# Expert units whole in one step, six in a row, in a decoder's software pipeline

## What was changed

The table of steps is written out slot group by slot group in `ORDER`, with the step in which each enters. It has 116 steps. The A and B slots of groups 0, 1 and 2 enter in steps 0 to 23 without a gap; then five rounds of 12 steps follow with A of one group, E of the group three before, and B; then E of groups 5, 6 and 7.

An expert unit can now lie whole in one step (`True`): gates 0 to 3, then values 0 to 3 behind them, output products 0 and 1 at the end of the step and 2 and 3 in the next. In the five rounds the six units of a group lie in steps 7 to 12 of the round, and A slots are at their values in steps 3 to 6 of it. A few units of groups 0 and 1 stay split over two steps. The transposed and the plain input are loaded separately, and `acc` and `xd` have two buffers, by group.

```diff
-POSITIONS = [("A", b, 0) for b in range(NB)] + [("B", b, 0) for b in range(NB)] + [("E", b, 2) for b in range(NB)]
-STEPS = len(POSITIONS)
-LAST = NG + 2
-TAIL = 10
...
-def expert_step(i, p):
-
-    t = STEPS * (i - 1) + p - 1
-    n, r = divmod(t, STEPS)
-    return (n, r) if 0 <= n < NG else (None, 1)
...
+ORDER = [("A", 0, 0), ("B", 0, 4), ("A", 1, 8), ("B", 1, 12), ("A", 2, 16), ("B", 2, 20)] + \
+    [(st, n, 24 + 12 * at + late) for at in range(5) for st, n, late in (("A", 3 + at, 0), ("E", at, 4), ("B", 3 + at, 8))] + \
+    [("E", 5, 84), ("E", 6, 93), ("E", 7, 102)]
+IN = {(st, n): t for st, n, t in ORDER}
+T_END = IN["E", NG - 1] + 14
+
+
+def expert_units():
+
+    gates, values = {}, {}
+    for n, units in enumerate(UNITS):
+        for unit, (t, in_one) in enumerate(units):
+            gates[t], values[t if in_one else t + 1] = (n, unit), (n, unit)
+    return gates, values
+
+
+FULLS = [[(31 + 12 * at + unit, True) for unit in range(6)] for at in range(5)]
+UNITS = [[(13, False), (15, True), (16, True), (17, True), (18, True), (19, False)],
+         [(21, False), (23, True), (24, True), (25, True), (26, True), (27, False)]] + FULLS + \
+    [[(89, True), (90, True), (91, True), (92, True), (93, True), (94, True)]]
...
-        xd = sb("xd", [128, NB, 128])
+        xd = sb("xd", [128, 2, NB, 128])
...
-        acc = sb("acc", [128, NB, 128])
+        acc = sb("acc", [128, 2, NB, 128])
...
+                gates, vals, rest = GATES.get(t), VALUES.get(t), VALUES.get(t - 1)
+                alone, joined = (None, vals) if gates else (vals, None)
                 if g: scores_split(g)
-                expert_products(i, p, 0)
+                expert_gate(gates, 0)
+                expert_value(alone, 0)
                 if v: values(v)
-                expert_products(i, p, 1)
+                expert_gate(gates, 1)
+                expert_value(alone, 1)
                 if g: scores(g, 0)
                 if v: back_oT(v)
                 if h: queries_T(h, g)
-                misc_product(i, p, 0)
-                if gates: expert_products(i, p, 2)
-                else: expert_out_product(expert_out(i, p, 0))
+                misc_product(t, 0)
+                expert_gate(gates, 2)
+                expert_out_product(alone, 0)
                 if f: front_xT(f, g, h)
                 if early: back_yT(v)
                 if v: back_pcs(v)
-                if gates: expert_products(i, p, 3)
-                else: expert_products(i, p, 2)
+                expert_gate(gates, 3)
+                expert_value(alone, 2)
                 if h: scores_T(h, 0)
                 if f: front_proj(f)
                 if early: back_out(v)
                 if v: back_pcs_T(v)
-                if gates: expert_out_product(expert_out(i, p, 0))
-                else: expert_products(i, p, 3)
+                expert_out_product(rest, 2)
+                expert_value(alone, 3)
+                expert_value(joined, 0)
                 if g: scores(g, 1)
                 if v: back_kv(v)
-                misc_product(i, p, 1)
-                expert_out_product(expert_out(i, p, 1))
+                misc_product(t, 1)
+                expert_value(joined, 1)
+                expert_out_product(rest, 3)
+                expert_out_product(alone, 1)
                 if v: back_lin(v)
+                expert_value(joined, 2)
                 if h: scores_T(h, 1)
                 if v and not early: back_yT(v)
-                misc_product(i, p, 2)
+                expert_out_product(joined, 0)
+                expert_value(joined, 3)
+                misc_product(t, 2)
                 if v and not early: back_out(v)
+                expert_out_product(joined, 1)
```

More of the change, by code:

```diff
@@ L49, in reach @@
     eng.wait_ge(sem, value)
[L52 to L75, removed]
@@ new lines, with misc_products @@
+GATES, VALUES = expert_units()
+X = [units[0][0] for units in UNITS]
+Y = [units[-1][0] + (2 if units[-1][1] else 3) for units in UNITS]
+W = [IN["E", n] + 7 for n in range(NG)]
+XT = [(11, 2), (19, 2)] + [(X[n] - 3, 2) for n in range(2, NG - 1)] + [(87, 0)]
+def misc_products():
+    misc = {}
+    for n in range(NG):
+        x, y, w = X[n], Y[n], W[n]
+        for place, entry in ((XT[n], ("xT", 0, n)), ((x - 1, 2 if n == NG - 1 else 0), ("router", 0, n)),
+                             ((y + 1, 1), ("agent", 1, n)), ((y + 1, 2), ("agent", 2, n)),
+                             ((y + 2, 0), ("agent", 3, n)), ((y + 2, 1), ("agent", 4, n)),
+                             ((y + 3, 0), ("agent", 5, n)), ((y + 3, 1), ("agent", 6, n)), ((y + 3, 2), ("agent", 7, n)),
+                             ((y + 4, 1), ("agent", 8, n)), ((y + 5, 0), ("agent", 9, n)),
+                             ((y + 5, 1), ("agent", 10, n)), ((y + 5, 2), ("agent", 11, n)),
+                             ((w + 3, 0), ("fp8 xT", 0, n)), ((w + 3, 2), ("fp8 product", 0, n))):
+            assert place not in misc
+            misc[place] = entry
+    return misc
@@ L94, in program, with slots, slot_at @@
+MISC = misc_products()
+def slots():
+    found = {}
+    for st, n, t in ORDER:
+        for b in range(NB):
+            found[t + b] = (st, b, n, len(found), len(found) % 12)
+    return found
+SLOT_AT = slots()
+SLOTS = list(SLOT_AT.values())
+END = {(st, n): k for st, b, n, k, u in SLOTS if b == NB - 1}
+def slot_at(t):
+    return SLOT_AT.get(t)
 def program(step):
-    for i, p in PROGRAM:
-        step(i, p)
+    for t in range(T_END):
+        step(t)
 def bank_uses():
     uses = []
-    for i, p in PROGRAM:
-        g, h = (slot_at(i, p - lag) for lag in (1, 2))
+    for t in range(T_END):
+        g, h = slot_at(t - 1), slot_at(t - 2)
@@ L105, in bank_uses @@
         for half in range(2):
             uses += [("S", g, 2 * half), ("S", g, 2 * half + 1)] if g else []
-            uses += [("X",) + x for x in (misc_at(i, p, 0),) if x and half == 0]
-            uses += [("X",) + x for x in (misc_at(i, p, 1),) if x and half == 1]
+            uses += [("X",) + MISC[t, half]] if (t, half) in MISC else []
             uses += [("T", h, 2 * half), ("T", h, 2 * half + 1)] if h else []
-        uses += [("X",) + x for x in (misc_at(i, p, 2),) if x]
+        uses += [("X",) + MISC[t, 2]] if (t, 2) in MISC else []
@@ L398, in _ @@
             load_ctxB(0)
-            load_x(1)
             sp.wait_ge(s_ffn_split, 4)
             sp.dma_start(wtmp, v1_d.rearrange("e d f -> d e f")).then_inc(s_wtmp, 16)
[L404 to L412, removed]
+            for t in range(T_END):
+                for n in range(NG):
+                    if n and t == IN["A", n - 1] + 4: load_x_T(n)
+                    if n and t == IN["A", n - 1] + 7: load_x(n)
+                    if n and t == IN["B", n - 1] + 4: load_ctxB(n)
+                    if t == (IN["E", n - 1] + 5 if n else IN["E", 0] - 8): load_E(n)
+                    if t == W[n] + 7: store(n)
+            for n in range(NG):
+                if W[n] + 7 >= T_END: store(n)
             sp.wait_ge(s_yout_free, 16 * (NG + 1))
@@ L638, in expert_out_product, with expert_gate @@
                 last.then_inc(s_y2, 1)
-            def expert_products(i, p, x):
-                n, r = expert_step(i, p)
-                if n is None:
+            def expert_gate(unit, x):
+                if unit is None:
                     return
-                c = 4 * (r // 2) + x
+                n, c = unit[0], 4 * unit[1] + x
                 e, q, m = CH[c]
-                gate = r % 2 == 0
-                if gate and c == 0:
+                if c == 0:
                     pe.wait_ge(s_gT_ev, 2 * n + 2)
@@ L650, in expert_products @@
                     pe.wait_ge(s_gTl, n + 1)
-                if x < 2 and gate:
+                if x < 2:
                     reach(pe, s_h, n * NC + c - 1)
-                elif x < 2:
+                else:
+                    pe.wait_ge(s_gelu, n * NC + c - 1)
+                bank, fs = (pA, pB)[x % 2], slice(128 * q, 128 * q + m)
+                pe.matmul(bank[0:m, :], w1h[:, e, fs], gTh[:, n % 2], start=True, stop=False)
+                pe.matmul(bank[0:m, :], w1h[:, e, fs], gTl[:, n % 2], start=False, stop=False)
@@ L654, in expert_products, with expert_value @@
+                pe.matmul(bank[0:m, :], w1l[:, e, fs], gTh[:, n % 2], start=False, stop=True).then_inc(s_gate, 1)
+            def expert_value(unit, x):
+                if unit is None:
+                    return
+                n, c = unit[0], 4 * unit[1] + x
+                e, q, m = CH[c]
+                if x < 2:
                     pe.wait_ge(s_gelu, n * NC + c + 3)
-                elif gate:
-                    pe.wait_ge(s_gelu, n * NC + c - 1)
                 else:
                     pe.wait_ge(s_h, n * NC + c - 1)
-                bank, hi, lo = (pA, pB)[x % 2], w1h if gate else v1h, w1l if gate else v1l
@@ L660, in expert_products @@
[L660 to L664, removed]
```

(111 more changed lines are left out.)

150 lines of the change are left out of this document (60 added, 90 removed).

## The program it belongs to

```python
x = _layernorm(x + attn0(x))        # 16 heads, causal; plus a linear path over two segments of 64  -> "A"
x = _layernorm(x + xattn0(x, ctx))  # 16 heads over 120 context tokens, with biases                 -> "B"
x = _layernorm(x + moe(x))          # 8 experts of width 352, the best 2 of 8 by a router           -> experts
x = _layernorm(x + agent_attn(x))   # one agent column per sequence                                 -> "agent"
x = _layernorm(x + xattn1(x, ctx))  # 16 heads over the same context                                -> "E"
x = _layernorm(x + fp8_linear(x))   # rows scaled and rounded to fp8, one 128x128 product           -> "fp8"

# moe: every expert is computed for every token
h = gelu(xt @ w1[e]) * (xt @ v1[e])          # per expert e: 128 -> 352
y = h @ w2[e]                                # 352 -> 128
out = sum over the top 2 of expert_weights * y + bias
```

## The kernel as it stood

| | |
|---|---|
| median of 3 runs | 1660.32 us (1650.9 to 1661.17) |
| profiled execution, its own time | 1655.71 us |
| its span in the trace | 1653.9 us |
| mean granted TensorE clock | 0.888 |
| TensorE busy | 1333.9 us (81%) |
| VectorE busy | 1050.6 us (64%) |
| ScalarE busy | 779.4 us (47%) |
| GpSimd busy | 671.7 us (41%) |
| L635, expert output products on TensorE | 217.4 us |
| L545, values on TensorE | 118.3 us |
| L1202, maxima of the scores on VectorE | 192 in all, two for each slot |

### One profiled run, no edit

One profiled execution on the slowest core, in us unless ns is written; L12 is line 12 of the kernel. 1 busy time (PEld: TensorE's weight loads), 2 busy tenths in 40 slices (PEclk: granted clock), 3 DMA queues, 4 the chain that ended last, 5 costly groups with the idle time before them and its releaser, 6 DMA issues.

```text
span 1653.9 us, 35568 instructions
## 1 busy us (share of the span) xinstructions
PE 1333.9 (81%) x13578; PEld 911.4 (55%) x13578; DVE 1050.6 (64%) x2600; ACT 779.4 (47%) x1431; POOL 671.7 (41%) x1211
## 2 busy tenths in 40 slices
PE   3775778888898888978898888988898988988464
PEld 1453446555665565645565565655665566656342
DVE  3453557466667667676776677776776686666453
ACT  2332445554465444644556445644556446535131
POOL 3423333245434543455333544355244453353531
PEclk9655789999999899998999799989999799999565
DMA  5000000100000000100000000100000000001000
GB/s 134 2 28 22 7 2 14 31 1 2 14 13 20 1 15 8 31 1 2 14 20 19 2 14 13 26 2 1 21 20 12 2 1 12 22 7 25 0 8 7
DMA packets 43289, 24.63 MB, mean 15 GB/s; under 512 B 23408, under 2 KB 42992, under 8 KB 43120
## 3 DMA queue, kind: packets, MB, share of 16 engines
q1 hardware_dynamic: 40704, 21.43, 4.9%
q10 hardware_dynamic: 2416, 0.91, 0.2%
HBM read 20.24 MB, written 2.10 MB: 14 GB/s over the span
## 4 chain that ended last, share of the span: by engine, by line
PE 29%; issue 16%; DVE 14%; POOL 10%; ACT 5%; DVEq 0%; POOLq 0%; ACTq 0%
DVE sc L1192 4%; PE pY L635 4%; PE pR L532 3%; PE pR L486 2%; POOL Pq L1002 2%; ACT P L835 2%; PE pO L545 1%; DVE smax L1202 1%; PE pR L673 1%; PE pA L661 1%; PE pO L554 1%; PE pB L661 1%; POOL split L964 1%; PE pA L662 1%; PE pA L663 1%
## 5 line engine op out<-in xcount | busy, mean ns | idle before, releaser
L835 ACT ACTIVATE P<-pR 120x512 f32<-120x512 f32 (+1 forms) x384 | 208.4, 595 | 270.9 <-PE pR L532 269.7
L1025 POOL TENSOR_TENSOR rstd<-ve,half 128x1 f32<-128x1 f32 x96 | 54.6, 568 | 537.9 <-DVE ve L1279 537.9
L1202 DVE TENSOR_REDUCE smax<-sc 128x8 f32<-128x960 f32 (+1 forms) x192 | 225.0, 1172 | 3.2 <-issue 0.3
L635 PE MATMUL pY<-w,ffn_buf 128*128 128x128 f32 (+1 forms) x1536 | 217.4, 286 | 8.5 <-DVE ffn_buf L1355 6.4
L1192 DVE TENSOR_TENSOR sc<-pR,mask 128x480 f32<-128x480 f32 x256 | 155.6, 649 | 92.6 <-issue 36.3
L635 PEld LDWEIGHTS pY<-w,ffn_buf 128*128 128x128 f32 (+1 forms) x1536 | 191.1, 195 | 18.2 <-issue 9.3
L964 POOL TENSOR_SCALAR split<-qk 128x128 f16<-128x128 f32 (+1 forms) x288 | 89.2, 334 | 221.6 <-ACT vaug L810 141.2
L820 ACT ACTIVATE splitT<-pM 128x1024 f16<-128x1024 f16 x96 | 98.5, 1026 | 79.4 <-PE pM L472 79.2
L1192 DVE TENSOR_TENSOR sc<-pR,causal 128x512 f32<-128x512 f32 x128 | 82.2, 683 | 81.9 <-POOL Pq L1002 45.6
L545 PE MATMUL pO<-P,vaug 120*32 120x128 f32 (+1 forms) x3072 | 118.3, 301 | 9.9 <-ACT P L835 8.6
L545 PEld LDWEIGHTS pO<-P,vaug 120*32 120x32 f32 (+1 forms) x3072 | 88.0, 120 | 52.2 <-issue 34.7
(11 more groups left out here) (260 smaller groups left out, 2982.4 us busy)
## 6 DMA issues: line engine op xcount, KB each, us to landing
mask_twice<-in_mask SPq DMA_DIRECT2D x32, 120.0 KB, 3.0
x0T<-in_xT SPq DMA_DIRECT2D x8, 256.0 KB, 2.9
x<-in_x SPq DMA_DIRECT2D x8, 256.0 KB, 3.3
out<-yout SPq DMA_DIRECT2D x8, 256.0 KB, 2.3
ctxBT<-in_ctxT SPq DMA_DIRECT2D x8, 240.0 KB, 2.8
ctxET<-in_ctxT SPq DMA_DIRECT2D x8, 240.0 KB, 2.7
mask<-in_mask SPq DMA_DIRECT2D x8, 240.0 KB, 3.0
ffn_buf<-in_w SPq DMA_DIRECT2D x1, 1408.0 KB, 7.9
```

The source lines that it names most:

```text
L635: last = pe.matmul(pY[:, 128 * b:128 * b + 128], Hh[0:m, c % 4, 128 * b:128 * b + 128], w2[0:m, e, q, :], start=(q == 0 and b == 0), stop= ...
L835: act.activation(P[0:mw(st), j, :, :], bank_of("T", k, j)[0:mw(st), :].rearrange("p (g c) -> p g c", g=NQ), ACT.Exp).then_inc(s_exp, 1)
L1202: dve.tensor_reduce(smax[:, u % 2, js, :], sc[:, js, :, 0:mw(st)], AX.X, ALU.max).then_inc(s_max, 1)
```

## Measured

New time over old: 1.0411, so slower.

The changed kernel took 1725.07 us (median of 4 runs, 1721.81 to 1726.67) against 1660.0 us before: a ratio of 1.0411, 95% interval 1.0384 to 1.0437. It is 65 us slower, where 71 us less had been forecast, and lies above the range of 1540 to 1632 us. The profiled execution took 1724.34 us, its span is 1722.5 us.

The account below looks back on a forecast made before the run. TensorE was taken to set the pace in steady rounds, except in first-attention steps, where it waits for chains over VectorE. From 1660 us, 35 us for five rounds and 36 us for the fill came off: 1589 us, range 1540 to 1632.

Parts of the forecast that it names:

- A round of before: Steady round of the kernel before: about seven steps at 16.7 us and five at 12.5 us, 179 us in all.
- The first-attention steps: Four steps of a steady round: 16.7 us less 4.9 us of expert work, chains taking 0.7 back, 12.5 us each.
- The 0.7 us: In steady first-attention steps, the part of the 4.9 us saving that chains would take back: 0.7 us a step.
- The two other steps without a unit: Two bare steps of each steady round after the change, put at 9 us each within a round of 172 us.
- The six steps with a whole expert unit: Six full steps of a steady round after the change: 12.5 us plus 4.9 us of expert work, 17.4 us each.
- The fill was to gain 36 us: Four empty steps after the first eight slots: 50 us of slack closed, less about 14 us of step growth, 36 us gained.
- The drain was to gain nothing: After the last expert: the chain of router, agent and last attention stays, so nothing is gained.
- The strongest way to the other side: Steady rounds: chains hold bare first-attention steps near 16 us, clock sinks, full steps 18.5 us; kernel about 1700 us; slower 0.07.

## Looking back

### Why the prediction was wrong

The main cause of the 65 us: taking the expert work out of the four steps of a round in which the first attention is at its values shortened them by next to nothing (in the round examined 78.8 us before and 78.6 us after; in two others 74.1 us after), while the eight steps that took the work over became 23.8 us longer there (105.5 to 129.3 us). The fill had gained 39 us; from slot 24 to slot 84, five rounds, the changed kernel took 1034.9 us against 918.5, with three expert units more in the stretch. The four steps did not shorten because two other limits held them: TensorE's granted clock fell to 0.50 to 0.67 in them, from 0.86 to 0.92, and a chain over GpSimd and VectorE kept TensorE waiting. With nine useless matmuls put into each of 15 bare steps (steps without an expert unit) the kernel got 18 us faster, and the clock in the four steps of the round examined came back to 0.81 to 1.00. With the attention's output `yo` computed ahead of the next scores on VectorE it got 22 us faster. With both it took 1661.45 us, and the four steps 60.8 us. With the expert units of three rounds spread over two steps again it took 1676.99 us, and such a round 184.4 us, as before the change.

- **A round of before was put at seven steps of 16.7 us and five of 12.5.** Wrong in shape. Counting maxima in windows of 25 us smears the steps: there are four at 18.6 to 20.7 us (78.8 together) and eight at 11.6 to 16.2 us (105.5 together). The sum was near (179 against 184.3 us), but the steps to be relieved were not the number thought.
- **The first-attention steps were put at 12.5 us, for 4.9 us of expert work leave each and the chains take 0.7 us back.** This is the step that failed. They took 18.2 to 21.0 us, and the four 78.6 us where 50 us were forecast. Even with both limits eased they took 15.2 us each, some useless work included. The 0.7 us was a guess for the chain, made although a wait of 2.49 us was in view; and a relieved step was priced as if the clock would stay up. At half clock the matmuls that remain cost about double: 512 columns start 0.43 us apart at 939 us in the trace after and 0.22 us apart at 943 us:

```profile
939.40 0.63 PE L673 MATMUL pA<-gTh,w1h 128*128 128x512 f16 x1
939.83 0.63 PE L674 MATMUL pA<-gTl,w1h 128*128 128x512 f16 x1
...
943.07 0.38 PE L674 MATMUL pB<-gTl,w1h 128*128 128x512 f16 x1
943.29 0.38 PE L675 MATMUL pB<-gTh,w1l 128*128 128x512 f16 x1
```

  The Trainium skill, page "TensorE: Matmul & The Clock Gate", section "Wait — 56ns, not 53.3ns?", gives 426.7 and 215.7 ns from start to start of 512 columns for the two levels of 1.2 and 2.4 GHz; the trace agrees.
- **The two other steps without a unit were put at 9 us each.** The one right behind the units took 10.6 us, the other 16.5 us at a clock of 0.70, with TensorE idle 5.5 us: 27.1 us instead of 18. With nine useless matmuls in it that second step takes 14.1 to 15.5 us at a clock of 0.78 to 1.00.
- **The six steps with a whole expert unit were put at 17.4 us.** Right as a sum: 102.2 us against 104.4. Four of them take 16.1 to 16.7 us at full clock with TensorE busy 15.2 to 15.6 us. TensorE idles 1.1 us at most in each of these four, so gate, GELU, value and output in one step made no long chain of their own there.
- **The fill was to gain 36 us.** Right in size. Measured at ScalarE's copy to `splitT`, one for each slot, the changed kernel at slot 8 is 36.1 us ahead (143.1 against 179.2 us), which is the gap closed, and at slot 24, ahead of the five rounds, 39.4 us. Of these 16.0 are left at slot 28: the four steps between take 73.4 us against 49.9, as they hold whole expert units and reach the first attention's values, which the kernel before does later.
- **The drain was to gain nothing.** It gained 5.1 us from slot 86 on.
- **The strongest way to the other side** was named: chains hold the relieved steps, the clock sinks in them, a round takes 193 us and the kernel about 1700 us. It was the right mechanism, but slower was given a chance of 0.07. Its first-attention steps (16 us) were too short and its full steps (18.5 us) too long; 19.6 and 17.0 us were measured, and a round of 207.9 us.

That relieved steps stay long at a low clock could be seen ahead of time: in the fill of the kernel before, where no expert work runs yet, the four first-attention steps take 17.5 to 19.5 us, at a clock that falls from 0.71 in the first to 0.50 in the last. The first and the last of them:

```profile
43.60:61.10 17.50, 13.54 (x134) 8.48 (x137) 7.94 (x20) 6.30 (x13) 12.33 (x11) 0.71 0.00 0
...
99.30:116.90 17.60, 14.90 (x140) 10.40 (x143) 9.11 (x26) 5.06 (x10) 3.44 (x10) 0.50 0.00 1
```

The same page of the Trainium skill says in "What's actually happening" that "the default state is throttled, and activity releases the throttle". The runs with useless matmuls agree: with activity added, the clock went from 0.50 to 0.67 up to 0.81 to 1.00 and the four steps from 78.6 to 69.6 us.

Left open: whether the kernel before would gain as well from `yo` ahead of the scores. It too waits for `yo` there, 6.8 us in the four steps against 8.4 us after the change, so part of the 22 us may be a gain of its own and not a part of the loss. Also open: how much of the 23.8 us in the eight other steps can be had back with the units packed, and what else makes up the chain of a first-attention step, of which only the place of `yo` was tried. In the first of these steps, and in the one with the last output products, GpSimd also works off a mask part in four instructions (about 6.5 us each time); these were not moved.

### What to carry to other kernels

Work that stands beside a chain of waits is not a cost that leaves with it: before taking it out, find how long the step is without it, best in a stretch of the same trace that already runs bare (here the fill showed 17.5 to 19.5 us). Price the rest of TensorE's work at the clock that the thinner step will get, which here was lower. Leave the heavy work where TensorE would otherwise wait, and in small pieces: with half a unit in each, the four first-attention steps took 72.8 to 74.9 us, with none 74.1 to 78.6 us, while a whole unit in one of them made it 22.0 or 24.5 us long. For steps of unequal length, take their lengths from an instruction that comes once in each, and not from equal windows.

### What the runs showed of the hardware that was not expected

- Useless matmuls can pay: 1725.07 us without, 1706.7 us with three sets in each of 15 steps, 1701.61 us with eight sets, the last two not clearly apart.
- A high busy share did not keep the clock up. In the step from 882.04 us of the kernel after, TensorE is busy 17.48 of 19.45 us at a granted clock of 0.50, and in that from 921.46 us 16.59 of 18.19 us at 0.50, with no idle stretch above 1 us. With the useless matmuls of 512 columns in it and `yo` first, the same step as the former is busy 12.23 of 15.10 us at 1.00. Busy time grows as the clock falls, so it can't be read as a sign of a healthy clock.
- The low clock outlasts the bare steps: the first full step after them still starts at half (its matmuls of 512 columns 0.43 us apart; 0.90 on the mean, 17.66 us against 16.1 to 16.7 us for the later ones).
